# Two-layer CIN kernel: base rows kept in PSUM, low parts written over their products, one low part moved to GpSimd

**Trace summary.** One profiled execution on the slowest core, in us unless ns is written; L12 is line 12 of the kernel. 1 busy time (PEld: TensorE's weight loads), 2 busy tenths in 40 slices (PEclk: granted clock), 3 DMA queues, 4 the chain that ended last, 5 costly groups with the idle time before them and its releaser, 6 DMA issues.

```text
span 2121.7 us, 24999 instructions
## 1 busy us (share of the span) xinstructions
PE 2081.0 (98%) x6664; PEld 1240.8 (58%) x6664; DVE 2048.3 (97%) x908; ACT 1357.7 (64%) x4753; POOL 1168.1 (55%) x389
## 2 busy tenths in 40 slices
PE   2999999999999999999999999999999999999999
PEld 1566566566566566566556556556556556665654
DVE  3999999999999999999999999999999999999992
ACT  2567666667666666666666666666667667667664
POOL 4555755655655745745754755655655745755210
PEclk8999999999999999999999999999999999999999
DMA  6787677677677677677677677676676676676640
GB/s 191 188 198 166 167 187 160 166 188 156 169 188 154 170 188 156 169 187 156 170 188 155 169 190 151 172 190 149 174 189 149 173 190 150 172 192 150 162 93 1
DMA packets 165076, 351.80 MB, mean 166 GB/s; under 512 B 24737, under 2 KB 86433, under 8 KB 164866
## 3 DMA queue, kind: packets, MB, share of 16 engines
q1 hardware_dynamic: 156802, 342.61, 68.1%
q0 software_dynamic: 8192, 8.40, 1.5%
HBM read 187.34 MB, written 12.59 MB: 94 GB/s over the span
## 4 chain that ended last, share of the span: by engine, by line
PE 98%; DMA 1%; ACT 0%; SPq 0%; DVE 0%; POOL 0%; issue 0%; POOLq 0%
PE out L565 95%; PE out L629 1%; PE out L676 1%; DMA rot<-xs 0%; DMA stack<-turn_lo 0%; ACT out L746 0%; PE out L665 0%; PE out L679 0%; PE out L658 0%; PE spare L665 0%; PE spare L658 0%; POOL gathered L402 0%; DMA gathered<-table,idx_now 0%; DMA row_of_field<-field_row 0%; DMA xs<-gathered 0%
## 5 line engine op out<-in xcount | busy, mean ns | idle before, releaser
L565 PE MATMUL out<-prods,w_sb 128*128 128x512 f32 (+1 forms) x2816 | 1240.0, 585 | 24.0 <-DVE prods L473 23.9
L463 DVE TENSOR_TENSOR prods<-rot,hid 128x4096 f32<-128x4096 f32 x256 | 1133.3, 4427 | 8.3 <-DMA hid<-act 8.3
L565 PEld LDWEIGHTS out<-prods,w_sb 128*128 128x128 f32 x2816 | 530.5, 190 | 583.9 <-issue 547.9
L722 ACT CAST prod_hi<-prods 128x2048 fp32r<-128x2048 f32 (+1 forms) x256 | 472.7, 1846 | 600.6 <-PE out L565 595.7
L402 POOL DMA_INDIRECT gathered<-table,idx_now x256 | 778.7, 3042 | 69.0 <-issue 68.7
L410 POOL TENSOR_TENSOR prod_lo<-prods,prod_hi 128x512 fp32r<-128x512 f32 x64 | 372.9, 5827 | 781.7 <-ACT prod_hi L718 781.7
L489 DVE TENSOR_TENSOR prod_lo<-prods,prod_hi 128x2048 fp32r<-128x2048 f32 (+1 forms) x256 | 569.8, 2226 | 0.0
L565 PE MATMUL out<-prod_hi,w_hi 128*128 128x512 f32 (+1 forms) x1216 | 495.0, 484 | 0.0
L565 PE MATMUL out<-prod_lo,w_hi 128*128 128x512 f32 (+1 forms) x1216 | 380.8, 390 | 0.0
L565 PE MATMUL out<-prod_hi,w_lo 128*128 128x512 f32 (+1 forms) x1216 | 379.7, 389 | 0.0
L565 PEld LDWEIGHTS out<-prod_hi,w_hi 128*128 128x128 f32 x1216 | 225.4, 189 | 136.3 <-issue 106.9
(11 more groups left out here) (46 smaller groups left out, 367.8 us busy)
## 6 DMA issues: line engine op xcount, KB each, us to landing
rot<-xs SPq DMA_DIRECT2D x256, 512.0 KB, 6.4
hid<-act SPq DMA_DIRECT2D x128, 512.0 KB, 7.9
hid<-act SPq DMA_DIRECT2D x256, 256.0 KB, 7.7
base<-xs SPq DMA_DIRECT2D x64, 512.0 KB, 6.6
xs<-gathered SPq DMA_DIRECT2D x64, 128.0 KB, 6.1
stack<-turn_hi SPq DMA_DIRECT2D x128, 64.0 KB, 2.5
stack<-turn_lo SPq DMA_DIRECT2D x128, 64.0 KB, 2.5
gathered<-table,idx_now POOLq DMA_INDIRECT x256, 6.3
```

The source lines that it names most:

```text
L463: nc.vector.tensor_tensor(out_ap, tiles[:, :, :].rearrange("p (a t) n -> p a t n", a=2), factor.to_broadcast([P, NT, N]).rearrange("p (a t ...
L565: return nc.tensor.matmul(acc[:, at_col:at_col + z.shape[-1]], w, z, start=start, stop=stop)
L722: nc.scalar.copy(prod_hi[slot][:, c], split_prod[sslot].rearrange("p t n -> p (t n)")[:, c]).then_inc(hi_ready, 1)
```

**Timings so far.**

| what | value |
|---|---|
| median of 3 runs | 2123.04 us (2121.45 to 2123.14) |
| profiled execution, its own time | 2123.47 us |
| its span, first to last instruction | 2121.7 us |
| TensorE busy | 2081.0 us (98%) |
| VectorE busy | 2048.3 us (97%) |
| ScalarE busy | 1357.7 us (64%) |
| GpSimd busy | 1168.1 us (55%) |
| mean granted TensorE clock | 0.997 of full speed |

**Computes.**

```python
def _cin_layer(h, x0, W, b):
    z = jnp.einsum('bhd,bmd->bhmd', h, x0).reshape(bsz, H * M, d)
    out = jnp.einsum('bcd,oc->bod', z, W) + b[None, :, None]
    return jax.nn.relu(out)
...
out0 = _cin_layer(inputs, inputs, W0, b0)
next_hidden = out0[:, :half, :]
direct0 = out0[:, half:, :]
direct1 = _cin_layer(next_hidden, inputs, W1, b1)
result = jnp.concatenate([direct0, direct1], axis=1)
return jnp.sum(result, axis=-1)
...
h = jnp.concatenate([z, dense_ctx], axis=1)
h = jnp.maximum(h @ W_top1 + b_top1, 0.0)
h = jnp.maximum(h @ W_top2 + b_top2, 0.0)
y = h @ W_top3
```

**Patch.**

- Every unit now splits the same four banks; before, unit (0,0) split three and unit (1,3) three and a half.
- The low part of a split product is written over that product; the separate buffers for low parts are gone, so a split product's place comes free when TensorE has used it.
- The first layer's factor is copied by ScalarE to PSUM (`near_base`), in the place that held one of that unit's products. The product of unit (0,0) is one instruction over four tiles, one of its two operands in PSUM.
- The low part of unit (1,3), 2048 columns, is GpSimd's (`low3`); GpSimd no longer makes the 512 columns of unit (0,0), which VectorE now makes in full.
- At the start, loads and products of block 0 are ordered anew, its turned pairs are added last, and the first layer of block 1 accumulates in another PSUM tile.

```diff
...
+COPY_BASE_AT = 3
...
-SPLIT_COLS = {(0, 0): 3 * BANK, (1, 0): 4 * BANK, (1, 1): 4 * BANK, (1, 2): 4 * BANK, (1, 3): 7 * BANK // 2}
+SPLIT_COLS = {(0, 0): 4 * BANK, (1, 0): 4 * BANK, (1, 1): 4 * BANK, (1, 2): 4 * BANK, (1, 3): 4 * BANK}
...
-        prod_lo = [sb(f"prod_lo{u}", [P, (NT - SPLIT_FROM) * N], f32r) for u in range(RING)]
+        low = nc.alloc_sbuf_tensor_at("low", [P, SRING * (NT - SPLIT_FROM), N], f32r,
+                                      offset=prods_at + SPLIT_TILES * N * 4)
+        low_prod = [low[:, (NT - SPLIT_FROM) * u:(NT - SPLIT_FROM) * (u + 1), :] for u in range(SRING)]
...
-        far_prod = spare[:, :, :].rearrange("p h n -> p (h n)")
+        near_base = spare[:, :, :].rearrange("p h n -> p (h n)").rearrange("p (t n) -> p t n", t=1)
...
+        def layer0_acc(c):
+
+            return out1[1] if c == 0 else out0
...
-                done = 1 if j is None and c == 1 else unit_index(k - 2, L0_POS) + 1
-                work_out(sp, done, nth * 32)
-                wait(sp, prod_ready, done)
+                work_out(sp, k - 1, nth * 32)
+                if j is None and c == 1:
+                    sp.wait_ge(prod_ready, 1)
+                elif not (j is None and c == 0):
+                    sp.wait_ge(base_copied, k - 1)
...
-            load_rots(0, None)
+            load_rot(0, 0, 0, first_loaded)
+            load_rot(0, 0, 1, head_loaded[0])
             load_turn(0, None)
+            load_rot(0, 0, 2, tail_loaded[0])
+            load_rot(0, 0, 3, tail_loaded[0])
             store(1, None)
             load_rots(1, None)
+            load_base(1, None)
             load_turn(1, None)
             copy_stack(0, None)
-            load_base(1, None)
...
-            def low0(k, slot, sslot):
-
-                pool.wait_ge(hi0_ready, k + 1)
-                nc.gpsimd.tensor_tensor(prod_lo[slot][:, N:N + BANK], split_prod[sslot][:, 1, 0:BANK],
-                                        prod_hi[slot][:, N:N + BANK].bitcast(fp32),
-                                        ALU.subtract).then_inc(lo0_ready, 1)
+            def low3(k, slot, sslot):
+
+                c = slice(0, SPLIT_COLS[(1, NHT - 1)])
+                pool.wait_ge(hi_ready, unit_index(k + 1, 0))
+                nc.gpsimd.tensor_tensor(low_prod[sslot].rearrange("p t n -> p (t n)")[:, c], split_prod[sslot].rearrange("p t n -> p (t n)")[:, c],
+                                        prod_hi[slot][:, c].bitcast(fp32), ALU.subtract).then_inc(low3_ready, 1)
...
-                if c + 1 < NB:
-                    low0(at(c + 1, j), *slots(c, L0_POS))
+                if 0 < c < NB - 1:
+                    low3(at(c, j) - 1, *slots(c - 1, US - 1))
...
-                wait(dve, lo_ready, index - SRING + 1)
-
...
+            def layer0_of_block0():
+
+                dve.wait_ge(base_loaded, 16)
+                for t, loaded in ((0, first_loaded), (1, head_loaded[0])):
+                    dve.wait_ge(loaded, 16)
+                    nc.vector.tensor_tensor(whole_prod[0][:, t, :], rot[0][:, t, :], base[:, 0, :],
+                                            ALU.mult).then_inc(opening_ready, 1)
+                make_turn(0, None)
+                dve.wait_ge(tail_loaded[0], TAIL_DMAS * 16)
+                nc.vector.tensor_tensor(split_prod[0], rot[0][:, 2:4, :], base[:, 0:1, :].to_broadcast([P, 2, N]),
+                                        ALU.mult).then_inc(prod_ready, 1)
+
+            def layer0_product(slot, sslot, c, j):
 
                 k, r, nth = at(c, j), c % ROTS, nth_of(c, j, ROTS)
-                room(index)
-                dve.wait_ge(base_loaded, (k + 1) * 16)
-                dve.wait_ge(head_loaded[r], nth * HEAD_DMAS * 16)
-                a = nc.vector.tensor_tensor(whole_prod[slot], rot[r][:, 0:2, :],
-                                            base[:, 0:1, :].to_broadcast([P, 2, N]), ALU.mult)
-                if isinstance(index, int) and index == 0:
-                    a.then_inc(opening_ready, 1)
+                dve.wait_ge(base_copied, k)
+                dve.wait_ge(head_loaded[r], nth * HEAD_DMAS * 16 - (16 if r == 0 else 0))
                 dve.wait_ge(tail_loaded[r], nth * TAIL_DMAS * 16)
-                nc.vector.tensor_tensor(split_prod[sslot][:, 1, :], rot[r][:, 3, :], base[:, 0, :], ALU.mult)
-                nc.vector.tensor_tensor(far_prod, rot[r][:, 2, :], base[:, 0, :], ALU.mult).then_inc(prod_ready, 1)
...
+                product(slot, sslot, near_base, rot[r])
...
-                if x[0] == 0:
-                    nc.vector.tensor_tensor(prod_lo[slot][:, 0:N], far_prod, prod_hi[slot][:, 0:N].bitcast(fp32),
-                                            ALU.subtract).then_inc(lo_ready, 1)
-                    return
-                c = slice(0, SPLIT_COLS[x])
-                nc.vector.tensor_tensor(prod_lo[slot][:, c], split_prod[sslot].rearrange("p t n -> p (t n)")[:, c],
+                nc.vector.tensor_tensor(low_prod[sslot].rearrange("p t n -> p (t n)")[:, c], split_prod[sslot].rearrange("p t n -> p (t n)")[:, c],
...
-            layer0_product(0, 0, 0, 0, None)
-            make_turn(0, None)
+            layer0_of_block0()
+            low_turn(0, None)
             low_part(0, 0, 0, (0, 0))
-            low_turn(0, None)
...
+                        layer0_product(slot, sslot, c + 1, j)
+                    if before and (pos > 0 or order is LAST_STEP):
                         low_part(index - 1, before[1], before[2], before[0])
...
-                early = SPLIT_FROM * HALVES
-                pe.wait_ge(opening_ready, 1)
-                for n, term in enumerate(whole[:early]):
-                    add_up(out0, term, start=n < HALVES, stop=False)
-                turn_pairs(0, start=False)
-                pe.wait_ge(prod_ready, 1)
-                for n, term in enumerate(whole[early:]):
-                    mm = add_up(out0, term, start=False, stop=False)
+                for n, term in enumerate(whole):
+                    if n % HALVES == 0:
+                        pe.wait_ge(opening_ready, n // HALVES + 1)
+                    mm = add_up(out0, term, start=n < HALVES, stop=False)
                 mm.then_inc(whole_used, 1)
-                split_part((0, 0), 0, 0, 0, out0, 0)
+                split_part((0, 0), 0, 0, 0, out0, lo_ready, 1, last=False)
+                turn_pairs(0, out0, start=False, stop=True)
...
-            def split_part(x, index, slot, sslot, acc, block_of0=None):
+            def split_part(x, index, slot, sslot, acc, low_sem, low_count, last=True):
                 _, parts = terms_of(x, slot, sslot)
                 used = [term[0] for term in parts]
-                pe.wait_ge(lo_ready, index + 1)
-                if x[0] == 0:
-                    pe.wait_ge(lo0_ready, block_of0 + 1)
+                pe.wait_ge(low_sem, low_count)
...
-                    acc = out1[b] if x[0] == 1 else out0
+                    acc = out1[b] if x[0] == 1 else layer0_acc(c)
                     if x[0] == 0:
-                        turn_pairs(k + 1)
+                        turn_pairs(k + 1, acc)
                     if x == (1, 0):
                         wait(pe, sums1_ready, k - 1)
+                        if c == 1:
+                            pe.wait_ge(sums0_ready, 2)
                     whole_part(x, index, slot, sslot, acc)
-                    if before:
-                        split_part(before[0], index - 1, before[2], before[3], before[1], k + 1)
+                    last = order is LAST_STEP
+                    if before and pos == 0 and not last:
+                        split_part(before[0], index - 1, before[2], before[3], before[1], low3_ready, k)
+                    elif before:
+                        split_part(before[0], index - 1, before[2], before[3], before[1],
+                                   lo_ready, lows(k, pos - 1, last))
...
-                if x[0] == 0:
-                    nc.scalar.copy(prod_hi[slot][:, N:N + BANK], split_prod[sslot][:, 1, 0:BANK]).then_inc(hi0_ready, 1)
-                    nc.scalar.copy(prod_hi[slot][:, 0:N], far_prod).then_inc(hi_ready, 1)
-                    return
...
+            def copy_base(k):
+
+                act.wait_ge(base_loaded, (k + 1) * 16)
+                wait(act, prod_ready, unit_index(k - 2, L0_POS) + 1)
+                nc.scalar.copy(near_base[:, 0, :], base[:, 0, :]).then_inc(base_copied, 1)
...
+            high_turn(0, None)
             high_part(0, 0, 0, (0, 0))
-            high_turn(0, None)
             high_turn(1, None)
-            relu0(0, 0, 1, 1)
-            pool0(0, 0, 0, BS)
+            copy_base(1)
+            act.wait_ge(stack_used, 1)
+            relu0(0, 0, 1, 1, out0)
...
+                    if pos == COPY_BASE_AT and c + 2 < NB:
+                        copy_base(at(c + 2, j))
+                    if pos == 0 and c == 0:
+                        pool0(0, 0, 0, BS, out0)
...
```

(97 more changed lines are left out.)

**Predicted.** TensorE and VectorE were taken as both full, with a wait for GpSimd eating most of VectorE's relief. Blocks save 6 us and the start 4: 2123 - 6 - 4 = 2113 us, range 2096 to 2132.

**After the run.** Slower: a run takes 0.51% more time than it did.

The changed kernel takes 2134.84 us (median of 5 runs, 2133.07 to 2136.18) against 2123.04 us (2121.45 to 2125.78): ratio 1.0051, 95% interval 1.004 to 1.0062. It became slower by about 12 us.

What follows compares the result with a forecast made beforehand.

Steps and rivals of the forecast that it cites:

- TensorE's saving: In each block, one and a half more split banks save TensorE 0.23 us, from 31.89 to 31.66 us.
- The step that failed: From TensorE's 31.66 us and VectorE's 31.6 to 31.9 us, a block was taken as 31.8 us, 0.1 less.
- VectorE's cycle: VectorE's work per block falls from 31.9 to about 30.8 us; waiting for GpSimd brings it to 31.6 to 31.9.
- a wait for GpSimd's low part: Beside unit (0,0)'s product, GpSimd's 2048 columns take about 5.1 us, ending near 7.4 where VectorE's work ends at 6.6.
- VectorE's relief: VectorE's work per block falls from 31.9 to about 30.8 us, most of it lost to waiting for GpSimd.
- The head: At the start, 4.29 us of TensorE work behind the stack moves ahead of it; counted as 4 us saved.
- The way to slower that was named: VectorE's SBUF instructions interrupt GpSimd's low part, making it late for TensorE: about 1 us a block, 2180 us; slower 0.20.

**Why the prediction was wrong.**

The prediction was 2113 us, faster; the kernel took 2134.84 us, slower than before's 2123.04.

**Main cause.** The change took time from TensorE and VectorE and left ScalarE, which was not in the sum, as the engine that sets the end of a block. Two of its delays that the kernel before had room for came onto the path. Over the 60 blocks between 113.69 us, where both kernels are level, and the last the changed kernel fell 12.7 us behind: 9.1 us in the eight blocks in which the inner loop of six blocks jumps back to its start, 3.6 us in the 52 others. First, at the end of each block TensorE now waits for the first-layer sums, which ScalarE makes in the PSUM tile that is overwritten next: with nothing changed but the order of two rows of sums on ScalarE, the kernel took 2119.17 us, and an ordinary block 31.65 in place of 31.98 us. Second, where the loop jumps back ScalarE stands still for 4.2 to 5.5 us, and the high part that it owes VectorE comes 1.5 to 2.8 us late: with the loop written out the kernel took 2122.75 us and the eight long blocks were gone. With both edits it took 2106.09 us.

**TensorE's saving was right, but could not be had.** The prediction read 6.23 us for a unit and reckoned 31.66 us of TensorE work for a block with one and a half more split banks; with both of ScalarE's delays out of the way every block takes 31.65 us. In the changed kernel the stretch from the end of the split part of (1,1) to the turned pairs is the place where it is lost. TensorE's work in it fell from 6.69 to 6.23 us, since unit (1,3) lost half a whole bank. ScalarE's work in it is the high part of (1,3), which starts at the same moment, and twelve groups of sums: 6.16 us before and, as the high part grew from 1.69 to 1.90 us, 6.37 us after. Before, ScalarE was done 0.5 us early; after, TensorE waits about 0.3 us for it, and a block takes 31.98 us: longer than the 31.89 of before, although TensorE has less to do.

**The step that failed** is the one from the engines' work to the length of a block. The prediction took the longer of TensorE's own work (31.66 us) and VectorE's cycle, which a wait for GpSimd's low part was to stretch to 31.6 to 31.9 us, and settled on 31.8 us; ScalarE had no term. The runs showed 31.98 us in an ordinary block and 32.7 to 34.0 us at the loop's jumps, both set by ScalarE, and 31.65 us with its two delays gone. VectorE's wait itself was read rightly: GpSimd's low part ran beside the product from PSUM and VectorE's next SBUF instruction waited for it, 1.1 us a block. It took 4.60 us where 5.1 were counted. (The Trainium skill, "GPSIMD Engine Reference", section "Elementwise — side-by-side cycle accounting", gives 4497 ns for an add of that length and 2293 on VectorE; the trace has 4598 and 2280 for these subtractions.) But it was not the bound. With the sums reordered and the loop written out VectorE still loses 0.75 us a block there, and the block goes at TensorE's rate. ScalarE was busy only 64% of the span before; what counts is the stretch between the event that releases it and the one that needs it.

**VectorE's relief did harm at the loop's jump.** The high part of (0,0) cannot start before TensorE is at its turned pairs, before and after. VectorE comes for it one product later, to make the low part. Before, that was 4.3 us after the high part's end in an ordinary block (1009.12 to 1013.42 us); after, VectorE starts that product sooner and the high part is longer, and it is 2.6 us (1014.46 to 1017.07). The gap on ScalarE, 4.4 to 5.1 us before, mostly just fitted into the first (the three longest made their blocks 0.1 to 0.4 us longer); it does not fit into the second. The eight blocks concerned took 9.1 us more than before. This account of the two leads is read from the timelines; no run changed the lead alone. That the jump itself was no new cost is shown by the kernel before with its loop written out: 2123.52 against 2124.07 us.

**The head gave 0 to 2 us where 4 were counted.** In the profiled run of the changed kernel it gave nothing. The first layer's output of block 0 was indeed ready earlier: its ReLU starts at 38.74 us against 43.18. But the loads of the hidden rows stood in SyncE's queue behind a store, the turned rows and the stack, which waited for a gather; the first was issued at 41.8 us and the product that needs them started 2.3 us earlier (49.49 against 51.79), not 4. TensorE then idled 3.3 us for that product, and did the eight matmuls behind it in 6.54 us, where the same eight take 3.59 us in the steady part: the granted clock was on its lower level, 1.2 GHz, for part of it, 0.66 of full speed on average from 50 to 60 us against 0.74 before. The next unit began at 63.15 us against 62.55, and at 113.69 us both kernels are level. The same head also ran with the clock up: in the profiled run with the sums reordered TensorE idled 3.4 us at the same place, the granted clock was 1.00 from 50 to 60 us, and those eight matmuls took 3.70 us; the third turned pairs stood at 79.84 us, 2.0 us ahead of both kernels (81.81 before, 81.85 after). In the four runs with this head that product started 2.0 to 2.6 us earlier than before, so the late loads took 1.4 to 2.0 of the 4 us; in the changed kernel's own run the lower clock took most of the rest. Why the clock was up in the one run and not in the other was not looked into.

**The way to slower that was named** (GpSimd shut out by VectorE in the middle of its low part, 2180 us) did not occur: the low part took 4.59 to 4.63 us in all 62 blocks that have it. The kernel became slower by another way, which was not named. The price of what did occur was 12 us, just outside the range that ended at 2132.

**What to carry to other kernels.**

When two full engines are relieved together, list for each semaphore on the tight loop how long before its waiter it is signalled, for the engines of low busy share too: the smallest of these leads, not the busy shares, says how much of the gain can be had. Ask of every lead that the change shortens what irregular delay it has been covering, such as a jump of a loop. On an engine that feeds two others, put the work that someone waits for ahead of the work that nobody waits for; here that order was worth about 15 us (14.6 us of it over the 60 blocks) and cost nothing.

**What the runs showed of the hardware.**

ScalarE stood still for 4.2 to 5.5 us at each place where its loop of six blocks (about 74 recorded instructions a block, 4752 over 64) jumped back, in both kernels, and not at all with the loop written out. TensorE and VectorE showed no idle time of that kind at the same jumps; GpSimd waits there for ScalarE in every block, so that a gap of its own would not be seen. The Trainium skill, "Advanced Engine Details and Errata", section "Control Flow Timing", gives about 51 ns for a branch that is always taken and about 108 ns for a compare and branch. The gap here is far longer than either. What it consists of was not tried.
